# A graph kernel's picked rows: the sum over the highs put right behind its product on VectorE

## The diff under test

`sum_pick` is called right behind `multiply_pick`, ahead of the odd batch's `messages`, and no longer behind them. Its waits and operands are the same. The keys and masks of the next pick stay behind `messages`.

```diff
@@ picks_before, picks_after
                 w = u // 2
                 if u % 2 == 1 and (not first or w > 0) and (not last or w == 0):
                     multiply_pick(PAIRS * i + w)
+                    sum_pick(i + (u + 2) // UNROLL, PAIRS * i + w, (u + 2) % UNROLL)
 
             def picks_after(i, u, first, last):
                 w = u // 2
-                if u % 2 == 1 and (not first or w > 0) and (not last or w == 0):
-                    sum_pick(i + (u + 2) // UNROLL, PAIRS * i + w, (u + 2) % UNROLL)
                 if u % 2 == 1 and not last:
                     k = PAIRS * i + w + 2
                     if w % 2 == 0:
```

## The program it belongs to

```python
h = jax.nn.relu(edge_feat @ W1 + b1)
w = (h @ W2 + b2).reshape(e, 4, MUL, MUL)
w_000, w_011, w_101, w_110 = (w[:, 0], w[:, 1], w[:, 2], w[:, 3])
s_e = s[src]
v_e = v[src]
m0 = ALPHA * (jnp.einsum('ei,eio->eo', s_e * sh0[:, None], w_000) + C110 * jnp.einsum('eim,em,eio->eo', v_e, sh1, w_110))
m1 = ALPHA * (jnp.einsum('ei,em,eio->eom', s_e, sh1, w_011) + jnp.einsum('eim,eio->eom', v_e * sh0[:, None, None], w_101))
out0 = jax.ops.segment_sum(m0, dst, num_segments=n)
out1 = jax.ops.segment_sum(m1.reshape(e, MUL * 3), dst, num_segments=n).reshape(n, MUL, 3)
...
x = _layernorm(x + ..., axis=-1)
```

## Where the time went without the edit

| | |
|---|---|
| median of 3 runs | 3470.95 us (3468.35 to 3472.86) |
| the profiled execution | 3470.98 us |
| its span in the trace | 3468.8 us |
| PE busy | 3170.5 us (91%) |
| DVE busy | 3229.2 us (93%) |
| ACT busy | 2712.5 us (78%) |
| POOL busy | 2598.5 us (75%) |
| mean granted TensorE clock | 0.998 |

### Its profile

One profiled execution on the slowest core, in us unless ns is written; L12 is line 12 of the kernel. 1 busy time (PEld: TensorE's weight loads), 2 busy tenths in 40 slices (PEclk: granted clock), 3 DMA queues, 4 the chain that ended last, 5 costly groups with the idle time before them and its releaser, 6 DMA issues.

```text
span 3468.8 us, 97172 instructions
## 1 busy us (share of the span) xinstructions
PE 3170.5 (91%) x24279; PEld 1956.7 (56%) x24279; DVE 3229.2 (93%) x8266; ACT 2712.5 (78%) x9783; POOL 2598.5 (75%) x2741
## 2 busy tenths in 40 slices
PE   6999999999999999999999999999999999999997
PEld 3555555555555555555555555555555555555554
DVE  9999999999999999999999999999999999999997
ACT  6887777777777777777777777777777777777776
POOL 7777777777777777777777777777777777777774
PEclk9999999999999999999999999999999999999999
DMA  4111111111111111111111111111111111111111
GB/s 111 35 34 34 34 34 34 34 34 35 34 34 34 34 32 34 34 34 34 35 34 34 34 34 35 34 34 34 34 35 34 34 34 31 34 34 35 34 34 40
DMA packets 206136, 125.73 MB, mean 36 GB/s; under 512 B 107711, under 2 KB 180228, under 8 KB 205956
## 3 DMA queue, kind: packets, MB, share of 16 engines
q0 software_dynamic: 87584, 45.02, 9.6%
q1 hardware_dynamic: 118532, 80.49, 9.0%
HBM read 123.69 MB, written 1.60 MB: 36 GB/s over the span
## 4 chain that ended last, share of the span: by engine, by line
PE 23%; DVE 21%; POOL 21%; issue 17%; DMA 15%; DVEq 2%; POOLq 1%; SPq 0%; ACT 0%; ACTq 0%
POOL rows L414 21%; DMA rows<-x_rows_dram,src_slot 13%; PE pick_ps L477 9%; DVE prod L807 5%; PE w_ps L447 5%; PE win_ps L460 5%; DVE prod L797 5%; DVE win_sum L898 2%; DVE prod_s L785 2%; DMA src_slot<-src_dram 2%; PE w_ps L441 2%; DVE sum_s L814 2%; PE hid_ps L432 2%; DVE inputs L792 1%; PE pick_ps L496 1%
## 5 line engine op out<-in xcount | busy, mean ns | idle before, releaser
L414 POOL DMA_INDIRECT rows<-x_rows_dram,src_slot x2737 | 2598.3, 949 | 836.9 <-issue 728.8
L593 ACT ACTIVATE inputs<-rows,sh_slot 128x32 f32<-128x32 f32 x3125 | 747.8, 310 | 716.4 <-DMA rows<-x_rows_dram,src_slot 688.5
L477 PE MATMUL pick_ps<-x_high,masks 128*128 128x384 f32 (+1 forms) x3104 | 1143.1, 368 | 0.0
L477 PE MATMUL pick_ps<-x_low,masks 128*128 128x384 f32 (+1 forms) x3104 | 1057.3, 341 | 0.0
L460 PE MATMUL win_ps<-prod,onehot 128*32 128x360 f32 x6250 | 636.0, 477 | 220.2 <-issue 145.1
L447 PE MATMUL w_ps<-w_sb,hidden 64*128 64x256 f32 x6250 | 805.8, 377 | 0.3 <-ACT hidden L581 0.3
L601 ACT ACTIVATE dist<-cst,dst_sb 128x32 f32<-128x32 f32 x3125 | 737.3, 308 | 9.4 <-DVE general L978 9.4
L797 DVE TENSOR_TENSOR prod<-w_ps,inputs 128x768 f32<-128x768 f32 (+1 forms) x782 | 740.6, 947 | 0.0
L477 PEld LDWEIGHTS pick_ps<-x_high,masks 128*128 128x128 f32 x3104 | 582.0, 188 | 280.4 <-issue 277.9
L447 PEld LDWEIGHTS w_ps<-w_sb,hidden 64*128 64x128 f32 x6250 | 604.2, 189 | 61.1 <-ACT hidden L581 0.8
L477 PEld LDWEIGHTS pick_ps<-x_low,masks 128*128 128x128 f32 x3104 | 584.3, 188 | 2.1
(11 more groups left out here) (71 smaller groups left out, 2206.7 us busy)
## 6 DMA issues: line engine op xcount, KB each, us to landing
feat_slot<-feat_dram SPq DMA_DIRECT2D x196, 256.0 KB
rows<-x_rows_dram,src_slot POOLq DMA_INDIRECT x2737
node_slot<-pick_keys_dram SPq DMA_DIRECT2D x195, 64.0 KB
sh_slot<-sh_dram SPq DMA_DIRECT2D x196, 32.0 KB
src_slot<-src_dram SPq DMA_DIRECT2D x196, 8.0 KB
y_sb<-x_table_dram SPq DMA_DIRECT2D x1, 1664.0 KB, 10.5
dst_sb<-dst_dram SPq DMA_DIRECT2D x4, 392.0 KB, 6.6
acc<-x_cols_dram SPq DMA_DIRECT2D x1, 1200.0 KB
```

The source lines that it names most:

```text
L414: pool.indirect_dma_start(out=rows[:, u, t, :], out_offset=None, in_=x_rows, in_offset=bass.IndirectOffsetOnAxis(ap=src_slot[u // LOAD][:, ...
L477: mm = pe.matmul(pick_ps[:, 0:some * ROW], masks[s][:, low, :], table[:, low, 0:some, :].rearrange("p h c -> p (h c)"), start=low == 0 and ...
L593: op = act.activation(inputs[:, u % 2, t, 0:ROW], rows[:, u, t, :], ACT.Copy, scale=sh_slot[u // LOAD][:, u % LOAD, t, 0:1])
```

## Forecast, written ahead of the run

The prediction took POOL's gathers as the bound: 2,737 issues of 1.255 us make 3435.2 us of the 3468.8 us span. With DVE's some 40 us absorbed and the gathers still in front, it forecast 3472 us, range 3464 to 3492 us.

## Measured

About level: a run takes 0.32% more time than it did.

The change made the kernel slower by 0.3%: 3480.27 us median of 14 runs (3477.59 to 3487.18) against 3469.78 us of 14 (3467.19 to 3472.86), a ratio of 1.0032 with a 95% interval of 1.0025 to 1.0039. The profiled execution took 3478.72 us, with a span of 3476.5 us (3468.8 us before).

What follows compares the result with a forecast made beforehand.

Steps and rivals of the forecast that it cites:

- the likeliest case: Whole kernel: time within 0.2% of the kernel before, chance 0.71, against 0.06 for faster and 0.23 for slower.
- the only way to slower that the forecast priced: Loop of DVE and PE: 8.89 us, 0.1 us longer than POOL's pair, 39 us more in all, 3510 us; slower had chance 0.23.
- the larger effect: Odd batch's last product on DVE, and with it the scatter on PE: both come about 0.6 us later.
- 0.1 us a pair: Moved reduce on DVE: it can't start 0.08 us before its predecessor's end, adding some 40 us over 388 pairs.
- 8.7 us ... just below the 8.79 us of POOL: Loop of DVE and PE per pair with the change, 8.08 us before it, against seven gather issues on POOL.
- the gathers stay in front: POOL's gathers, about 8.79 us a pair, still set the pace over the changed loop's 8.7 us.
- 8.08 us: Loop of DVE and PE before the change: 3.29 us, 0.1 us to PE, and 4.69 us from scatter to L913.
- this should be absorbed: DVE before v_sh: 0.4 us of idle per pair takes up the 0.1 us per pair added by the moved reduce.

## Review

### Why the prediction was right and where it missed

**The outcome.** The forecast was 3472 us, in a range of 3464 to 3492 us, with no change as the likeliest case and slower at 0.23. Measured were 3480.27 us against 3469.78 us, ratio 1.0032. The range held; the likeliest case didn't come. That the range held was in part luck: the only way to slower that the forecast priced, the loop 0.1 us longer than the gathers, led to 3510 us, outside the range, and what came was a third case between the two.

**The main cause.** The move makes the loop of VectorE and TensorE as slow as the gathers, 8.763 us each for a pair of batches, so VectorE can't make up its later start any more, and the loop sets the end itself. Four numbers show it. VectorE's idle that ended with rows landing fell from 134.1 to 0.5 us. VectorE's first product of a pair stood 13.85 us behind the last gather for it at the third pair and 13.52 us at the 389th, where the kernel before went from 13.15 to 3.24 us. With one gather in seven left out the changed kernel still took 3481.59 us, where the kernel before fell to 3311.29 us. With 0.7 us a pair taken off TensorE's part of the loop, and the changed order of VectorE kept, the time was that of the kernel before (ratio 0.9998).

**Right: the gathers bound the kernel before.** The prediction read that from issues standing 1.255 us apart with a fixed gap, and VectorE waiting for rows. With six gathers to a pair instead of seven it took 3311.29 us.

**Right: where the price arises.** It said that the larger effect is the later end of the odd batch's last product, for which the scatter on TensorE waits, and gave exactly this loop as the way to slower. TensorE's idle ahead of the scatter that ended with that product grew from 72.1 to 244.6 us.

**Mis-sized: the start behind the product.** The prediction added 0.1 us a pair, since the sum waits for the product right ahead and can't start before its end. Measured, the sum starts 0.70 us after the product on average, an independent instruction 0.51 us after it: 0.19 us. With one gather in seven left out of both, moving the sum from right behind the product to a place between the odd batch's two large products gave back 78 us over 388 pairs, 0.20 us each. With all gathers, and one independent instruction put between the product and the sum, the kernel took 3472.56 us, as long as the one before (ratio 1.0002). It is the whole difference between costing 10 us and costing nothing. The Trainium skill, VectorE: DVE Perf Modes, section The DRAIN you can't avoid, has eight copies at 13.88 us both with a semaphore after each and with one after the last alone, so that the semaphore costs nothing extra there. In this trace the product signals its semaphore in either order; what costs is the wait for it in the instruction right behind. The independent instruction starts 0.08 us before the recorded end of the product, the dependent one 0.11 us behind it on average.

**Failed: "8.7 us ... just below the 8.79 us of POOL", so "the gathers stay in front".** The loop came out at 8.763 us, and the gathers, past their slow start, at 8.763 us as well. So the margin of 0.09 us was next to nothing: 0.06 us of it went to a loop longer than estimated, the rest to gathers quicker than 8.79 us. The rule applied to it was wrong, too. The longer of two rates sets the end only once the follower has caught up. The gathers begin at 3.5 us, VectorE reaches the third pair's first product at 49 us, 13 to 14 us behind the last gather for it, and a lag of about 3 us is what is left where it really waits for rows. The kernel before made up these 10 us at 8.34 us a pair and first waited for rows at 240 us. The changed kernel made up 0.3 us in the whole run. Its last pick then starts 9.0 us later, though the last gather is issued 1.5 us earlier. The traces of the variants with all gathers fit: with TensorE's part shortened VectorE begins 12.3 us behind and waits for rows from 329 us on; with one instruction between product and sum it begins 16.9 us behind, takes 8.57 us a pair, and waits from 656 us on. None of these runs changed the late start alone.

**Missed without effect on the forecast: VectorE's own work.** The loop before was put at 8.08 us, and nothing else but the gathers was set beside it. With one gather in seven left out the kernel before took 8.32 us a pair, with VectorE waiting only 0.09 us of it: its own work, about 8.2 us, stood between the loop and the gathers. So of the sum's 0.5 us ahead of the last product only half was a price, 92 us over the run with one gather in seven left out. That the rest went into the loop's slack below VectorE's own work is worked out from these times.

**Half right: "this should be absorbed".** VectorE's idle of 0.4 us a pair before the pair's first product was to take up the later start of the sum. It did vanish, yet in its place stand 113.7 us of waiting for the window of sums that TensorE turns before VectorE can add it up (8.0 us before). Idle time ahead of one wait is no reserve for another path that closes through a second engine.

### What to carry to other kernels

When a bound engine is only a few hundredths of a microsecond slower per round than the loop next to it, compare how far the follower lags at the start and at the end, too: it needs its surplus speed to catch up its later start. An average over the whole run hides this, as it takes in the slow rounds at the start; read both rates from the same pair of rounds. Look for a wait that another engine closes before counting an engine's idle as a reserve; an instruction put ahead of the last one that releases the other engine costs its length in that loop, less the slack that the loop had. And keep one independent instruction between a product and the reduce that reads it: here it decided between 10 us and nothing.

### What the runs showed of the hardware

A reduce that waits by a semaphore for the 128x416 product right ahead of it on VectorE starts 0.70 us after that product's start on average (0.71 us in the pair shown), an independent instruction 0.51 us after it. With one instruction of 0.41 us between them nothing of the difference was left. Not every wait for the instruction right ahead costs that much: the small product that waits for the reduce of 0.41 us ahead of it starts 0.03 us behind its end. Why the two differ is open.

The chain that ended last can name the wrong engine: with one gather in seven left out of the kernel before it gives TensorE 95% and puts down as "issue" the gaps ahead of the scatters, 92.5 us in 305 cases, though in the pair shown the gap ends 0.10 us behind the end of VectorE's product that the scatter needs. VectorE itself waited for others only 0.09 us a pair.

The pace of the indirect gathers differed between chips: 949 ns busy on average with a last start of 3434.8 us for the kernel before on the first one, 952 ns and 3443.6 us for a kernel of as many gathers on another, where the kernel before took 3478.43 us instead of 3469.78 us. By these times a change that lengthens the other loop should weigh less on such a chip; the changed kernel with all its gathers wasn't run there.
